# Attention's two hidden layers moved among the warm-up matmuls of a fused adaptive-LoRA kernel

### What is the reference?

```python
# attention over 8 kernels, from a condition vector of 128 per batch
h = gelu(cond_128 @ W0 + b0)                    # 128 -> 128
h = gelu(h @ W1 + b1)                           # 128 -> 128
att = softmax(h @ W2 + b2)                      # 8 logits
agg_w = einsum('bk,koi->boi', att, weight)      # one 128 x 128 mix per batch
agg_b = att @ bias_k
y = einsum('boi,bih->boh', agg_w, x) + agg_b[:, :, None]
# feed-forward with LoRA experts
base = einsum('bsd,od->bso', y, W_base) + b_base
w = sparsemax(einsum('bsd,ed->bse', y, W_router) + b_router)
hh = einsum('bsd,edr->bser', y, lora_A)
out = x + base + einsum('bser,bse,ero->bso', hh, w, lora_B)
```

### Which lines change?

ScalarE issues the load of the pack and of b2 before anything else, and its first activation is a small gelu on the ones, into a new one-column tile. The two hidden-layer products stand behind the fourth and the sixth warm-up matmul of full width, of which there are seven instead of nine. Both gelus stand ahead of chunk 0's rounding on ScalarE. VectorE takes the last layer behind its first `lo_x`, the logits' product stands behind chunk 1 and its companion, and the maximum, the exponential and the norm come earlier in their engines' orders.

```diff
@@ -79,9 +79,10 @@
 CP_END = CP_B0 + 2
 
 
-PE_HIDDEN1, PE_HIDDEN2, PE_LOGITS = 2, 3, 6
-ACT_GELU1, ACT_GELU2, ACT_EXP = 6, 7, 11
-DVE_LAST_LAYER, DVE_MAX, DVE_NORM = 8, 10, 11
+
+PE_HIDDEN1, PE_HIDDEN2, PE_LOGITS = -4, -2, 1
+ACT_EXP = 9
+DVE_MAX, DVE_NORM = 4, 10
 PROD_HOME = 6
 
 
@@ -92,12 +93,12 @@
 
 AHEAD = [None, [3, 3, 4, 3, 2, 3, 4, 5], [5, 5, 5, 5, 5, 5, 5, 5], [5, 5, 5, 5, 5, 5, 5, 5]]
 
-PACK_AFTER, SMALL_AFTER, KERN_AFTER = 2, 3, 9
+KERN_AFTER = 9
 BK_AFTER, LORA_AFTER, BIAS_AFTER = 9, 10, 12
 RES_AFTER = [14, 15, 22, 29, 39]
 BIAS_AT = 7
 EARLY_CHUNKS = 3
-WARM_SMALL, WARM_UP = 4, 9
+WARM_SMALL, WARM_UP = 4, 7
 
 
 LOW_AT, HWT_AT, MIX0_AT = 6, 10, [12, 12, 13, 13]
@@ -150,6 +151,7 @@
         ident = sb("ident", [P, P])
         ones_r = sb("ones_r", [P, P], F32R)
         pack = sb("pack", [P, CP_END])
+        table = sb("table", [P, 1])
         hid = sb("hid", [P, 2, BATCH])
 
         terms = sb("terms", [P, BATCH, KERN])
@@ -327,10 +329,6 @@
                 else:
                     load_pair(chunks_of(u)[0] // 2)
                     load_x(u)
-                if u == PACK_AFTER:
-                    sp.dma_start(pack[:, :], cond_pack).then_inc(pack_in, 16)
-                if u == SMALL_AFTER:
-                    sp.dma_start(b2_row[:, :], b2.partition_broadcast(1)).then_inc(small_in, 16)
                 if u == KERN_AFTER:
                     sp.dma_start(kern[:, :, :], weight).then_inc(kern_in, 16)
             for i in range(PAIRS + 1, NP):
@@ -427,11 +425,14 @@
                     nc.scalar.activation(product(k)[:, b * CH:(b + 1) * CH], kern[:, k, :], ACT.Copy,
                                          scale=att_bc[:, b * KERN + k:b * KERN + k + 1]).then_inc(prod_done, 1)
 
+            act.dma_start(pack[:, :], cond_pack).then_inc(pack_in, 16)
+            act.dma_start(b2_row[:, :], b2.partition_broadcast(1)).then_inc(small_in, 16)
+
+            act.wait_ge(ones_set, 1)
+            nc.scalar.activation(table[:, :], ones_r[:, 0:1].bitcast(F32), ACT.Gelu)
+            gelu(0)
+            gelu(1)
             for u in range(U0):
-                if u == ACT_GELU1:
-                    gelu(0)
-                if u == ACT_GELU2:
-                    gelu(1)
                 if u == ACT_EXP:
                     act.wait_ge(att_dve, 2)
                     nc.scalar.activation(lg[:, :, :], lg[:, :, :], ACT.Exp).then_inc(att_act, 1)
@@ -677,8 +678,6 @@
                     raw, hi, _ = x_item(0)
                     dve.wait_ge(x_in[0], 16)
                     nc.vector.tensor_copy(hi, raw).then_inc(x_first, 1)
-                if u == DVE_LAST_LAYER:
-                    last_layer()
                 if u == DVE_MAX:
                     soft_max()
                 if u == DVE_NORM:
@@ -687,6 +686,7 @@
                     add_pair(chunks_of(u)[0] // 2)
                 if u == 0:
                     lo_x(0)
+                    last_layer()
                 if 1 <= u < SINGLES:
                     lo_x(u)
                 lo_w(u)
@@ -841,6 +841,7 @@
             pe.wait_ge(ones_set, 2)
             for i in range(WARM_UP):
                 mm(ps[:, 0, i % BATCH, 0:WMAX], ones_r[:, :], u_hi[:, 0, :], start=True, stop=True)
+                attention(i - WARM_UP)
 
             for q in range(NW - CHUNKS):
                 n, c = q // CHUNKS, q % CHUNKS
```

### Where does the old version spend its time?

How to read it: one execution, slowest core, us unless ns; L and a number is a source line. 1 busy time by engine, 2 the same in 40 slices (tenths; PEclk the granted TensorE clock), 3 DMA queues, 4 the chain that set the end, 5 groups by cost and what they waited for, 6 DMA issues and landing times.

```text
span 222.1 us, 2764 instructions; the slowest of 8 cores (221.2 to 222.1 us)
## 1 busy us (share of the span) xinstructions
PE 217.2 (98%) x1103; PEld 190.1 (86%) x1103; DVE 149.3 (67%) x199; ACT 69.9 (31%) x109; POOL 19.1 (9%) x20
## 2 busy tenths in 40 slices
PE   8899999999999999999999999999999999999994
PEld 6699999988888888888888888888888888899994
DVE  3389969969999999999457382847252600997102
ACT  3378449998011611503031120601111102400000
POOL 0010003200000700000700000003300000030000
PEclk9999999999999999999999999999999999999999
DMA  5999999990598536584343375502411112507001
GB/s 128 257 307 312 309 314 236 288 318 34 122 262 287 182 94 189 120 257 145 69 167 97 96 210 168 142 0 97 134 55 47 47 50 48 141 0 208 12 20 47
DMA packets 18446, 33.41 MB, mean 150 GB/s; under 512 B 2562, under 2 KB 8834, under 8 KB 18178
## 3 DMA queue, kind: packets, MB, share of 16 engines
q1 hardware_dynamic: 16706, 30.63, 47.7%
q10 hardware_dynamic: 1728, 2.62, 3.2%
HBM read 29.05 MB, written 4.19 MB: 150 GB/s over the span
## 4 chain that ended last, share of the span: by engine, by line
PE 94%; DMA 3%; SPq 1%; ACT 0%; issue 0%; DVE 0%
PE ps L762 30%; PE ps L763 30%; PE ps L764 30%; DMA res<-in_w_tiles 3%; PE ps L776 2%; PE ps L789 1%; SPq L300 0%; ACT w_hi L375 0%; PE ps L869 0%; DVE res L669 0%; SPq L326 0%; SPq L324 0%; PE ps L901 0%; PE ps L898 0%; PE ps L835 0%
## 5 line engine op out<-in xcount | busy, mean ns | idle before, releaser
L762 PE MATMUL ps<-w_hi,x_hi 128*128 128x512 f32 (+2 forms) x302 | 108.5, 359 | 0.0
L763 PE MATMUL ps<-w_lo,x_hi 128*128 128x512 f32 (+2 forms) x302 | 108.2, 358 | 0.0
L764 PE MATMUL ps<-w_hi,x_lo 128*128 128x512 f32 (+2 forms) x302 | 108.1, 358 | 0.0
L762 PEld LDWEIGHTS ps<-w_hi,x_hi 128*128 128x128 f32 x302 | 57.0, 189 | 7.4
L763 PEld LDWEIGHTS ps<-w_lo,x_hi 128*128 128x128 f32 x302 | 57.0, 189 | 7.3
L764 PEld LDWEIGHTS ps<-w_hi,x_lo 128*128 128x128 f32 x302 | 56.9, 189 | 7.2
L375 ACT ACTIVATE w_hi<-w_raw 128x1024 fp32r<-128x1024 f32 (+2 forms) x32 | 29.6, 939 | 73.8 <-DMA w_raw<-in_w_tiles 44.8
L513 DVE TENSOR_TENSOR acc<-acc,w_raw 128x1024 f32<-128x1024 f32 (+2 forms) x28 | 29.9, 1068 | 13.3 <-DMA w_raw<-in_w_tiles 13.3
L481 DVE TENSOR_TENSOR w_lo<-w_raw,w_hi 128x1024 fp32r<-128x1024 f32 (+2 forms) x32 | 34.2, 1070 | 0.2 <-ACT w_hi L375 0.2
L369 POOL PARTITION_ALL_REDUCE wsum_bc<-wsum x5 | 17.8, 3550 | 165.3 <-DVE wsum L519 165.3
L481 DVE TENSOR_TENSOR u_lo<-ps,u_hi 128x1024 fp32r<-128x1024 f32 (+2 forms) x12 | 10.6, 911 | 26.4 <-ACT u_hi L375 26.4
(11 more groups left out here) (94 smaller groups left out, 133.3 us busy)
## 6 DMA issues: line engine op xcount, KB each, us to landing
w_raw<-in_w_tiles SPq DMA_DIRECT2D x21, 512.0 KB, 7.0
res<-in_x_rows SPq DMA_DIRECT2D x3, 1024.0 KB, 7.9
x_raw<-in_x_t SPq DMA_DIRECT2D x8, 256.0 KB, 7.9
x_raw<-in_x_t SPq DMA_DIRECT2D x4, 512.0 KB, 13.6
out<-res ACTq DMA_DIRECT2D x8, 256.0 KB, 2.4
w_raw<-in_w_tiles SPq DMA_DIRECT2D x7, 256.0 KB, 3.1
res<-in_w_tiles SPq DMA_DIRECT2D x8, 196.0 KB, 7.9
w_raw<-in_w_tiles SPq DMA_DIRECT2D x4, 392.0 KB, 12.5
```

The source lines that it names most:

```text
L762: mm(dst, a_hi, m_hi, start=start, stop=False)
L763: mm(dst, a_hi, m_lo, start=False, stop=False)
L764: return mm(dst, a_lo, m_hi, start=False, stop=stop)
```

### How long did it take before?

| | |
|---|---|
| median of 3 runs | 224.51 us (224.29 to 225.56) |
| profiled execution: time, span of its slowest core | 224.66 us, 222.1 us |
| TensorE busy (PE) | 217.2 us (98%) |
| VectorE, ScalarE, GpSimd busy | 149.3, 69.9, 19.1 us |
| ScalarE rounds chunk 0's weights (L375) | at 4.42 us |
| two products of the hidden layers (L829, L832) | at 17.4 and 19.7 us |
| last layer on VectorE (L536, L540) | at 22.9 us |
| table loads of ScalarE: at the start, gelu, exp | at 0.72, 17.70, 33.12 us; 1.28 us each |

### What happened to the run time?

The edit cost 1.1% of the run time.

The changed kernel takes 227.34 us (median of 4 runs, 226.81 to 227.74), and the kernel before beside it 225.03 us (median of 4, 224.29 to 228.27). The ratio is 1.011, 95% interval 1.0072 to 1.0147: slower by 2.3 us as the two medians stand, by 2.5 us by the ratio. The forecast was 224.6 us, in 223.7 to 226.1. The ratio leaves out the 228.27 us, a slow execution, and some chips of the experiments granted TensorE less clock in part or all of their executions, which is said with the run, where only what that clock doesn't touch is compared.

The account below looks back on a forecast made before the run. TensorE was taken to bound the kernel, busy 217.2 of 222.1 us. Pack bytes +0.3 and removed products -0.45 gave -0.15 us; with a quarter of a microsecond added for insufficient slack, the forecast was 224.6 us, range 223.7 to 226.1.

Parts of the forecast that it names:

- The length of chunk 0 and its companion: Start of TensorE's real work: the two need 4.4 us and end near 10.8 us.
- the strongest way to a slower kernel: Pack lands near 5 us, TensorE idles among warm-ups, chunk 0 runs partly at half rate, chunk 1 some 2 us later: 226.1 us.
- Chunk 0 starts near 6.4 us: Start of TensorE's stream: chunk 0's weights are rounded behind the second gelu, so it starts near 6.4 us instead of 5.60.
- inside the old gap of 0.98 us: TensorE's wait ahead of chunk 1, 0.98 us in the kernel before, was to absorb the later end of chunk 0.
- The cost of the pack's bytes: Loads ahead of chunk 1: 135 KB travelling before chunk 0 take about 0.5 us, 0.3 us of it on chunk 1's weights.
- The 0.45 us for the removed products: TensorE's full stream after chunk 1's start: two hidden-layer products leave it, saving 0.45 us in all.

Follow-up runs that it names:

- the early pack alone: Kernel before, with ScalarE issuing the loads of the pack and b2 ahead of everything: 238.38 us beside 237.84; again on another chip, 246.23 us beside 245.35.

### Why was the prediction wrong?

The forecast was no change, at 224.6 us; the changed kernel took 227.34 us, beside 225.03. **The main cause is that TensorE ran the first chunk at half rate on every core**, behind warm-up matmuls that the two hidden-layer products and the waits for them had broken up. Groups of four matmuls of 392 columns took 1.51 us (half rate) instead of 0.87 (full rate), until 9.2 to 12.4 us, where the kernel before was at full rate by 7.6 us at the latest. In one execution of the changed kernel with three more warm-ups, two cores began chunk 0 at the same 7.18 us; the one at full rate began its last matmul at 218.75 us, the one at half rate at 220.36 us. The four cores at full rate began it at 218.59 us on the mean, as the kernel before did (218.56 us), and the changed kernel at 220.41 us. So the half rate is 1.6 to 1.8 us of the 1.85 us by which TensorE ended later, and the cores without it show next to no loss. The rest of the slowdown, 0.56 us on the mean, lies behind the last matmul.

- **The length of chunk 0 and its companion (its products with block 1's weights), put at 4.4 us, was the step that failed.** I carried the full-rate length over to a start behind other warm-ups. It measured 5.5 to 6.8 us over the cores. Half rate stood in the forecast as the strongest way to a slower kernel, but only if the pack (the attention's inputs in one load) came near 5 us. In the changed kernel TensorE waited up to 0.83 us ahead of the first product, and on two cores not at all as far as the rows show; half rate came to all eight. The price named for that case, 226.1 us, was also too low.
- **"Chunk 0 starts near 6.4 us" was too early.** It was 6.5 to 7.5 us, mean 7.04. The order was right: pack, product, gelu, product, gelu, rounding. The forecast gave these steps no sum of their own; on the slowest core the pack's load took 3.71 us of the chain of waits, and from there to chunk 0 the two products, the two gelus and the rounding took 2.8 us.
- **That a later end of chunk 0 would fall "inside the old gap of 0.98 us" could hold on one core only.** That wait of TensorE ahead of chunk 1 stood on the core whose page I read. Of the other seven, six show no wait of TensorE between the warm-ups and chunk 2, and one 0.21 us ahead of chunk 0's companion. So the mean over the cores had next to no slack for a later chunk 0.
- **The cost of the pack's bytes, 0.3 us on chunk 1, fits, within the scatter of the traces.** With the early pack alone chunk 1 began at 10.82 and, in another run, at 10.71 us, against 10.48; but with two thin products among the warm-ups and the pack in its old place it began at 10.61 us. What the forecast left out is that the bytes reach chunk 0 first: with the early pack alone chunk 0 began at 6.26 and 6.13 us on the mean, against 5.73. In the changed kernel this is hidden, since chunk 0's rounding waits for the second gelu. The Trainium skill, "DMA: Bandwidth & Descriptors", section "Queues, rings and completion order", says that SyncE's and ScalarE's queues are rings on the same 16 transfer engines. The trace agrees: with the pack on ScalarE's queue, TensorE waited up to 1.44 us for chunk 0's weights, which SyncE's queue loads, and it waited on no core before.
- **The 0.45 us for the removed products was low.** Between chunk 2 and the last matmul the changed kernel took back 0.92 us. The logits' product, now ahead of chunk 2, is about 0.14 us of that, and in the kernel before one core had waited 0.93 us for the first gelu, 0.12 us of the mean; that leaves 0.66 us.
- **The end of the span was missing from the sum.** From the last matmul to the end it grew from 3.13 to 3.69 us. With two spare loads put back on SyncE its last two stores were issued in 0.90 us again instead of 1.07, and the time with the early pack fell from 246.23 to 245.28 us, beside 245.35 of the kernel before on that chip. The issue itself is 0.17 us of the growth; the cause of the rest stays open.

What exactly keeps the rate down is settled in part. Behind unbroken warm-ups TensorE reached full rate by 7.7 us in each of three kernels, and with two thin products without a wait among them by 7.8 us. A pause kept the half rate until 8.2, 8.3 and 10.9 us on three cores of six; only the last of these, behind the longest pause (0.75 us), is in the range of the changed kernel. With the hidden layers among seven warm-ups all 16 cores of two traces ran late, among ten warm-ups 5 of 16, and there cores with the same rows and no wait went either way. So the breaks make half rate likely, and whether it strikes also hangs on something that the rows don't show. The Trainium skill, "TensorE: Matmul & The Clock Gate", section "What's actually happening", says that the gate's observation runs free of the kernel, so the point of the rise varies. The two cores with nearly equal rows up to 7.18 us fit that. Which of the two breaks, thin product or wait, matters more with the real hidden layers wasn't separated, nor was the wait of 0.23 us behind the last warm-up, which every core of the changed kernel shows.

### What carries over to other kernels?

Warm-up matmuls are no free slot: as long as TensorE hasn't reached full rate, put nothing among them that waits for a load or another engine, or price the first real work at half rate; here that was 1.6 us on a core, more than the 0.9 us that the changed kernel took back later. Read the first 15 us on all cores before calling a wait slack, since the slowest core sets the time and a wait on one core needn't be on the next. And when a load moves to another queue, look at the last stores of the queue that it left.

### What did the hardware show that was not expected?

- The row of the granted clock reads 1.00 in the first 12 us of both kernels, while the matmuls' own durations show half rate (a warm-up of 512 columns every 0.42 us, a group of four of 392 in 1.51 us). The rate at the start is to be read from durations.
- On the core with the early pack alone whose warm-ups had already reached full rate, a pause ahead of chunk 0 did no harm: 1.44 us of idle TensorE, then 0.96 and 0.87 us for groups of four.
- Issuing the last two stores took 0.90 us on SyncE with the pack's and b2's loads in its queue, and 1.07 to 1.09 us without them, on every core, more than 200 us after those loads were issued.
